# Per-row expert bias on VectorE, an earlier last residual and counted ranks on TensorE in a two-layer cross-attention and mixture-of-experts kernel

## What was changed

The bias no longer goes through TensorE: each expert's bias is loaded from HBM as a row broadcast to 128 partitions, into the place of an `X` block that has been stored, and VectorE adds it to the tile's gathered rows by a slice whose number it reads into a register (`bias_of`, `add_bias`). The one-hot table of the experts, its constants and the split of the bias go. The last batch's residual stands in front of the one-hots of the first six batches instead of behind them. The running sums `chosen` go from VectorE; TensorE makes a pair of products for each batch instead (`ranks_from`), the last pair behind three `keep_warm` products. The last output product has a bank of its own and begins with its high halves. The write of the gather indices goes ahead of two small instructions.

```diff
...
         flat = work.rearrange("p a c -> p (a c)")
         XST = region(0, 2048).rearrange("p (j s k t) -> p j s k t", j=2, s=2, k=KT)
         ys = late.rearrange("p (j n) -> p j n", j=4)
-        onehT = region(2048, TILES * P)
-        ebias = V1w[:, 0:D]
-        ebias_r = region(RD + 4096, 512)
+        ebias = X
         places = region(0, B * P).rearrange("p (b n) -> p b n", b=B)
         before = late[:, 1024:1024 + P]
         ones = late[:, 1024 + P:1024 + 2 * P]
...
         def task_bank(b):
             return bank[7] if b < B - 1 else bank[3]
+
+        def y_bank(b):
+            return bank[7] if b < B - 1 else bank[1]
         def lnbank(t):
             return bank[6 + t % 2] if t < 3 * B else task_bank(t - 3 * B)
...
                 sp.wait_ge(ln_bias, b + 1)
                 sp.dma_start(XR[b * P:(b + 1) * P], XW[:, b, :]).then_inc(xr_stored, 16)
+            def load_bias(b):
+                sp.wait_ge(xr_stored, 16 * (b + 1))
+                sp.wait_ge(ln_T, 3 * B + b + 1)
+                sp.dma_start(ebias[:, b, :], expert_b[NE - 1 - b:NE - b].broadcast_to([P, D])).then_inc(eb_loaded, 16)
+
             XR_AT = {15: 0, 17: 1, 19: 2, 21: 3, 23: 4, 24: 5, 26: 6, 29: 7}
             for n in range(N_EARLY, NE * KT):
                 load_expert(chunk_of(n))
                 if n in XR_AT:
+                    if XR_AT[n]:
+                        load_bias(XR_AT[n] - 1)
                     store_rows(XR_AT[n])
-                if n == 27:
-                    sp.wait_ge(tables_made, 3)
-                    for at in (0, 32):
-                        sp.dma_start(ebias[at:at + NE], expert_b).then_inc(eb_loaded, 16)
+            load_bias(B - 1)
             for k in range(4):
                 sp.wait_ge(out_stored[k], 16 * len(range(k, TILES, 4)))
...
                     table_link(pool.memset(late[:, 1024:1280], 1.0))
                     table_link(pool.affine_select(out=before, in_=ones, compare_op=ALU.is_gt, fill=0.0, base=0,
                                                   pattern=[[1, P]], channel_multiplier=-1))
-                    table_link(pool.memset(ebias, 0.0))
                 first = tasks1(k)[0]
                 if first is not None:
                     ln_power(3 * B + first)
...
             normT_copy(B - 1)
             for n in range(26, 28):
                 expert_high(n)
-            act.wait_ge(eb_loaded, 32)
-            act.copy(ebias_r, ebias).then_inc(eb_hi, 1)
             for n in range((NE - 1) * KT, NE * KT):
                 expert_high(n)
...
                 n = last - first
                 dve.wait_ge(g1_part, CHOICE * last)
                 link(dve.tensor_copy(idxf[:, first:last].unsqueeze(2), idx1[:, first:last, 0:1]))
-                link(dve.tensor_tensor(oneh[:, first:last, :], iota8[:, :].unsqueeze(1).broadcast_to([P, n, NE]),
-                                       idxf[:, first:last].unsqueeze(2).broadcast_to([P, n, NE]), ALU.is_equal))
-                for b in range(first, last):
-                    dve.tensor_tensor(chosen[:, b + 1, :], chosen[:, b, :], oneh[:, b, :], ALU.add).then_inc(chosen_made, 1)
-                    dve.wait_ge(chosen_made, b + 1)
+                dve.tensor_tensor(oneh[:, first:last, :], iota8[:, :].unsqueeze(1).broadcast_to([P, n, NE]),
+                                  idxf[:, first:last].unsqueeze(2).broadcast_to([P, n, NE]), ALU.is_equal
+                                  ).then_inc(chosen_made, n)
             def expert_low(n):
                 c = chunk_of(n)
...
             def residual1(b):
                 dve.wait_ge(y1_mm, b + 1)
-                dve.scalar_tensor_tensor(out=X[:, b, :], in0=task_bank(b), scalar=gate[:, 1:2], in1=X[:, b, :],
+                dve.scalar_tensor_tensor(out=X[:, b, :], in0=y_bank(b), scalar=gate[:, 1:2], in1=X[:, b, :],
                                          op0=ALU.mult, op1=ALU.add).then_inc(y1_acc, 1)
                 dve.wait_ge(y1_acc, b + 1)
                 ln_stats(3 * B + b)
...
             rowsT_low(B - 1)
             expert_low(24)
             expert_low(25)
+            residual1(B - 1)
             one_hots(0, B - 2)
-            residual1(B - 1)
             for b in (B - 2, B - 1):
                 for part in range(CHOICE):
                     choose(b, part)
...
             expert_low(27)
             dve.wait_ge(g1_rank, 1)
-            dve.wait_ge(tables_made, 14)
+            dve.wait_ge(chosen_made, B)
+            dve.wait_ge(tables_made, 9)
             sq = scratch[:, 0:NE * NE].rearrange("p (e f) -> p e f", e=NE)
             link(dve.tensor_tensor(sq, bank[2][:, B * NE:(B + 1) * NE].unsqueeze(2).broadcast_to([P, NE, NE]),
                                    starts.unsqueeze(1).broadcast_to([P, NE, NE]), ALU.is_gt))
...
             link(dve.tensor_tensor(tl, first_slot.unsqueeze(1).broadcast_to([P, TILES, NE]),
                                    tile_starts[:, 0:TILES].unsqueeze(2).broadcast_to([P, TILES, NE]), ALU.is_le))
             link(dve.tensor_reduce(blockf, tl, AX_X, ALU.add))
+            dve.wait_ge(idx_mm, 1)
+            dve.tensor_scalar(idxs[:, 0:TILES], bank[0][:, 96:96 + TILES], float(NOBODY), None, ALU.add).then_inc(idx_made, 1)
             link(dve.tensor_scalar(infof, blockf, -1.0, float(NE + 1), ALU.mult, ALU.add))
             dve.tensor_copy(tile_block[0:1, 0:TILES], infof[0:1, :]).then_inc(blocks_made, 1)
             dve.wait_ge(blocks_made, 1)
-            dve.wait_ge(idx_mm, 1)
-            dve.tensor_scalar(idxs[:, 0:TILES], bank[0][:, 96:96 + TILES], float(NOBODY), None, ALU.add).then_inc(idx_made, 1)
-            dve.tensor_scalar(onehT.rearrange("p (j c) -> p j c", j=TILES),
-                              blockf.unsqueeze(2).broadcast_to([P, TILES, P]), erow, None,
-                              ALU.is_equal).then_inc(onehT_made, 1)
-            dve.wait_ge(eb_hi, 1)
-            dve.tensor_tensor(ebias_r[32:64], ebias[32:64], f32(ebias_r[32:64]), ALU.subtract).then_inc(eb_lo, 1)
             for n in range(28, NE * KT):
                 expert_low(n)
...
                 dve.tensor_tensor(XST[:, j % 2, 1], bank[4 + j % 2].rearrange("p (k t) -> p k t", k=KT),
                                   f32(XST[:, j % 2, 0]), ALU.subtract).then_inc(xs_lo, 1)
+            def bias_of(j):
+                return dve.value_load(tile_block[0:1, j:j + 1], min_val=1, max_val=NE)
+
+            def add_bias(j):
+                dve.wait_ge(gathered[j % ROWS], 16 * (j // ROWS + 1))
+                dve.wait_ge(xn_made, j + 1)
+                dve.scalar_tensor_tensor(out=row_of(j)[:, 0:D], in0=ebias[:, bass.ds(tile_biases[j] + (-1), 1), :].rearrange("p a n -> p (a n)"),
+                                         scalar=gate[:, 3:4], in1=row_of(j)[:, 0:D], op0=ALU.mult, op1=ALU.add
+                                         ).then_inc(eb_added, 1)
+
+            tile_biases = [bias_of(j) for j in range(2)]
             tile_low(0)
             tile_low(1)
+            dve.wait_ge(eb_loaded, 16 * B)
+            add_bias(0)
             for j in range(TILES):
                 dve.wait_ge(e_mm, j + 1)
                 dve.wait_ge(gathered[j % ROWS], 16 * (j // ROWS + 1))
                 if j == 0:
-                    dve.wait_ge(onehT_made, 1)
                     dve.wait_ge(idx_mm, 1)
                     dve.wait_ge(blocks_made, 1)
                 if j >= 4:
                     dve.wait_ge(out_stored[j % 4], 16 * (j // 4))
+                dve.wait_ge(eb_added, j + 1)
                 dve.scalar_tensor_tensor(out=ys[:, j % 4, :], in0=bank[j % 4], scalar=gate[:, 3:4], in1=row_of(j)[:, 0:D],
                                          op0=ALU.mult, op1=ALU.add).then_inc(y_done, 1)
                 if j + 2 < TILES:
                     tile_low(j + 2)
+                    tile_biases.append(bias_of(j + 2))
+                if j + 1 < TILES:
+                    add_bias(j + 1)
         @block.tensor
...
             def rows_out(b):
                 if b == 0:
                     pe.wait_ge(chunk_split, C_REST)
-                pe.wait_ge(o1_lo, b + 1)
-                mm = contract(pe, task_bank(b), [(hilo(OT1[:, b % 2], k), hilo(wout_r, k)) for k in range(KT)])
+                if b < B - 1:
+                    pe.wait_ge(o1_lo, b + 1)
+                    mm = contract(pe, y_bank(b), [(hilo(OT1[:, b % 2], k), hilo(wout_r, k)) for k in range(KT)])
+                else:
+                    pe.wait_ge(o1_hi, b + 1)
+                    for k in range(KT):
+                        for part in range(2):
+                            pe.matmul(y_bank(b), OT1[:, b % 2, 0, k, :], hilo(wout_r, k)[part], start=k == 0 and part == 0, stop=False)
+                    pe.wait_ge(o1_lo, b + 1)
+                    for k in range(KT):
+                        mm = pe.matmul(y_bank(b), OT1[:, b % 2, 1, k, :], hilo(wout_r, k)[0], start=False, stop=k == KT - 1)
                 mm.then_inc(y1_mm, 1)
             def rows_of_X(b):
...
```

(34 more changed lines are left out.)

## The computation

```python
x = x + tanh(g_xattn[0]) * L0_xattn(layernorm(x), ctx_4096, ...)
x = x + tanh(g_ffn[0]) * L0_ffn(layernorm(x), ...)
x = x + tanh(g_xattn[1]) * L1_xattn(layernorm(x), ctx_4096, ctx_4096, ..., mask_SxS2_bk0)   # 8 sequences of 128 rows, width 512
x = x + tanh(g_ffn[1]) * L1_ffn(layernorm(x), ...)

def L1_ffn(x, gate_w, gate_b, expert_w, expert_b):        # 8 experts of 512 x 512
    xf = x.reshape(-1, 512)                               # 1024 rows
    gates = softmax(xf @ gate_w.T + gate_b)
    selected = argmax(gates, axis=-1)                     # one expert for each row
    out = zeros((1024, 512))
    for j in range(8):
        yj = xf @ expert_w[j].T + expert_b[j]
        out = out + where((selected == j)[:, None], yj, 0.0)
    return out.reshape(x.shape)
```

## Baseline

| | |
|---|---|
| time, median of 3 runs | 1058.86 us (1058.48 to 1060.65) |
| profiled execution | 1059.06 us, its span 1057.3 us |
| busy share | PE 97%, PEld 81%, DVE 57%, ACT 48%, POOL 39% |
| chain that ended last, by engine | PE 85%, DVE 6%, ACT 3%, issue 2%, DMA 2%, POOL 1% |

### Its profile

How to read it: one execution, slowest core, us unless ns; L and a number is a source line. 1 busy time by engine, 2 the same in 40 slices (tenths; PEclk the granted TensorE clock), 3 DMA queues, 4 the chain that set the end, 5 groups by cost and what they waited for, 6 DMA issues and landing times.

```text
span 1057.3 us, 15763 instructions
## 1 busy us (share of the span) xinstructions
PE 1025.5 (97%) x5861; PEld 856.9 (81%) x5861; DVE 604.2 (57%) x1045; ACT 509.6 (48%) x1179; POOL 415.3 (39%) x334
## 2 busy tenths in 40 slices
PE   7999989999999999999999999999999999998897
PEld 5888878888888888888888888887888867776686
DVE  6712345554555455554554555775675868997643
ACT  4322255555454555554544554553223457876342
POOL 1500343333333333333333332453611557787253
PEclk9999999999999999999999999999999999999799
DMA  9836632222222222222222222232100211122320
GB/s 290 250 105 193 190 99 90 91 90 90 90 86 78 78 89 91 90 90 91 89 81 75 85 90 91 93 106 70 41 1 16 78 48 51 53 59 73 112 98 22
DMA packets 80698, 97.87 MB, mean 93 GB/s; under 512 B 8670, under 2 KB 43230, under 8 KB 80624
## 3 DMA queue, kind: packets, MB, share of 16 engines
q1 hardware_dynamic: 78224, 92.66, 27.8%
q0 software_dynamic: 2400, 4.21, 1.3%
HBM read 77.70 MB, written 22.81 MB: 95 GB/s over the span
## 4 chain that ended last, share of the span: by engine, by line
PE 85%; DVE 6%; ACT 3%; issue 2%; DMA 2%; POOL 1%; SPq 1%; POOLq 0%; DVEq 0%; ACTq 0%
PE PS L441 23%; PE PS L442 23%; PE PS L443 23%; PE PS L1721 5%; PE PS L2066 4%; PE PS L1894 1%; POOL work L798 1%; PE PS L1907 1%; DVE max L1461 1%; PE PS L1610 1%; DVE work L1454 1%; ACT work L1070 1%; DMA Kscr<-arena 1%; PE PS L1954 1%; PE PS L2031 1%
## 5 line engine op out<-in xcount | busy, mean ns | idle before, releaser
L441 PE MATMUL PS<-arena 128*128 128x512 f32 (+1 forms) x1016 | 373.9, 368 | 12.2 <-DVE arena L1177 7.2
L443 PE MATMUL PS<-arena 128*128 128x512 f32 (+1 forms) x1016 | 369.5, 364 | 0.0
L442 PE MATMUL PS<-arena 128*128 128x512 f32 (+1 forms) x1000 | 363.8, 364 | 0.0
L736 POOL TENSOR_TENSOR work<-work,rinv 128x1024 f32<-128x1024 f32 x64 | 121.2, 1893 | 337.2 <-DVE rinv L1279 337.2
L441 PEld LDWEIGHTS PS<-arena 128*128 128x128 f32 x1016 | 192.3, 189 | 45.4 <-DVE arena L1177 8.8
L443 PEld LDWEIGHTS PS<-arena 128*128 128x128 f32 x1016 | 192.1, 189 | 30.7
L442 PEld LDWEIGHTS PS<-arena 128*128 128x128 f32 x1000 | 189.7, 190 | 27.9
L946 ACT ACTIVATE work<-PS,nmax 128x256 f32<-128x256 f32 x256 | 119.0, 471 | 67.7 <-DVE nmax L1263 67.7
L1263 DVE TENSOR_REDUCE nmax<-PS 128x2 f32<-128x512 f32 x128 | 87.7, 687 | 76.7 <-PE PS L443 76.7
L939 ACT CAST arena_end<-PS 128x512 fp32r<-128x512 f32 x64 | 37.5, 586 | 177.3 <-PE PS L443 177.3
L441 PE MATMUL PS<-arena,arena_end 128*128 128x512 f32 x264 | 109.3, 414 | 0.6 <-DVE arena_end L1272 0.6
(11 more groups left out here) (178 smaller groups left out, 1332.2 us busy)
## 6 DMA issues: line engine op xcount, KB each, us to landing
arena<-Kscr SPq DMA_DIRECT2D x64, 256.0 KB, 3.0
arena<-Vscr SPq DMA_DIRECT2D x64, 256.0 KB, 2.6
raw<-in_Wq SPq DMA_DIRECT2D x32, 256.0 KB, 3.5
Kscr<-arena SPq DMA_DIRECT2D x32, 256.0 KB, 2.8
Vscr<-arena SPq DMA_DIRECT2D x32, 256.0 KB, 2.9
raw<-in_Wo SPq DMA_DIRECT2D x32, 256.0 KB, 3.5
raw<-in_expertT SPq DMA_DIRECT2D x32, 256.0 KB, 2.8
XR<-XW SPq DMA_DIRECT2D x8, 257.0 KB, 3.9
```

The costliest lines, as they stand in the source:

```text
L441: pe.matmul(acc, w[0], m[0], start=first, stop=False)
L442: pe.matmul(acc, w[0], m[1], start=False, stop=False)
L443: return pe.matmul(acc, w[1], m[0], start=False, stop=last)
L736: pool.tensor_tensor(pr, pr, rinv[:, c % 2, :].unsqueeze(2).broadcast_to([P, QUAD, KEYS]), ALU.mult).then_inc(p_norm, 1)
```

## A guess before measuring

TensorE was taken to limit the tile loop, and the last batch's serial chain the stretch ahead of the gather. Terms 3.6 + 0.35 + 0.5, about 4.4 us less, gave 1054.4 us, between 1051.0 and 1058.6.

## On the chip

Run time stayed within half a per cent, down by 0.25%.

| | before | after |
|---|---|---|
| median of 10 runs | 1058.86 us (1056.44 to 1060.84) | 1056.19 us (1055.10 to 1057.85) |
| profiled execution / its span | 1059.06 / 1057.3 us | 1057.29 / 1055.6 us |

The ratio is 0.9975, 95% interval 0.9965 to 0.9985: faster by 2.7 us, where 4.4 us had been forecast.

The account below looks back on a forecast made before the run.

Parts of the forecast that it names:

- Fifteen bias products: Tile loop: 15 bias products removed from TensorE's path at 0.24 us each, about 3.6 us less; called the surest term.
- VectorE has room for one addition more per tile: Tile loop: the addition (0.75 us) makes VectorE's work about 2.3 us plus a register read, under TensorE's 3.2 us.
- Indices written earlier: Ahead of the gather: writing the indices earlier saves about 0.35 us.
- The last residual 2.8 us earlier: Ahead of the gather: waiting for VectorE alone, moved before the one-hots, it starts near 976.3 instead of 979.15.
- The seven rank pairs: Behind the last gate: 28 passes, 3.1 or 6.6 us; front gains about 3 or loses about 2; 0.5 gain taken.

## Afterwards

### Why the prediction was right on faster, and why the gain was smaller

The forecast was 1054.4 us; measured were 1056.19, inside the range and on the faster side. The main cause of the gain is the bias product that left TensorE's tile loop: from the end of tile 1 to the last product the loop took 43.94 us before and 40.97 after. With everything but the bias changed, the kernel took 1059.01 us, beside 1059.48 for the kernel before, and no difference could be shown; with the bias moved as well, 1056.19. In the traces of these two changed kernels the first gather lands 0.10 us apart, counted from the last batch's row sums (VectorE's write of its last heads, from which the times after it are counted here), and the last product ends 2.90 us apart. The other parts of the change gain nothing that could be shown: with the bias alone moved the kernel took 1053.89 us, so they cost 2.3 us on top of it by the medians, and the intervals of the two ratios to before (0.9931 to 0.9958 and 0.9965 to 0.9985) lie apart.

- **Fifteen bias products of 0.24 us, 3.6 us off the path.** The mechanism held, the count did not. From the end of tile 1 to the last product the loop shrank by 2.97 us, 13 tiles at 0.23. Tile 0 gained nothing: its bias product (998.90 to 999.39 before) ran while TensorE waited for ScalarE's copy of the tile, which ended at 999.33, and the next product started at 999.47. Nor did tile 1: 0.24 + 2.86 us before, 0.12 of issue + 3.01 after. The term should have been 3.0.
- **VectorE has room for one addition more per tile.** Right: the addition took 0.755 us, and VectorE kept waiting for TensorE and ScalarE in the loop.
- **Indices written earlier, 0.35 us.** Half of it at the write, nothing behind it. From the ranks to the index write it was 5.42 us and is 5.24; the write now waits 0.27 us for TensorE's index products, which had been hidden behind the two instructions that it passed. But the gather that the write releases then took 4.12 us where it had taken 3.76, so that from the ranks to ScalarE's first step on tile 0 it was 10.43 us and is 10.63. In this case's traces the first gather took 4.12 to 4.26 us in the five kernels with the earlier write and 3.62 to 3.76 in the three without it; no run put this write back alone, so why it took longer stays open.
- **The last residual 2.8 us earlier.** Right, 2.85 us, and the clock stayed up for the last gate: 1.06 us instead of 1.88. But that it waits for VectorE alone, as the prediction had it, would not have held at its new place: in the kernel before, the output products that it adds ended 5.15 us after the row sums, later than the 4.82 at which it now starts. They now end at 4.41. The new order of these products, which had no term in the sum and was not run alone, is thus worth some 0.3 us here, an estimate from these three times.
- **The seven rank pairs, 3.1 us at full clock or 6.6 at the lower in TensorE's queue, for a gain of 3 or a loss of 2 us ahead of the gather; a gain of 0.5 was taken.** Between the two, 4.12 us, since the clock fell in their midst. With the three warming products and the last pair the stretch from gate to ranks is 6.26 us where it had been 3.10, so of 4.1 us won at the gate 0.96 is left at the ranks and 0.76 when the first gather lands. The 0.5 us taken was near that by luck: it stood between two cases, and no row said where the clock would fall. In the trace of the kernel with 27 warming products instead of 20 ahead of the first tile, which come behind the ranks, it fell two pairs earlier, and the ranks came 0.87 us later. With the running sums returned to VectorE the ranks were ready 2.2 us earlier and the kernel took 1054.74 us.
- **What the sum left out: GpSimd.** The bias on TensorE had needed 1.23 us of GpSimd's table writing. It pushed GpSimd's last two subtractions, which split the experts' weights, into the time of a small instruction of VectorE, the conversion of the chosen experts' numbers to fp32 ahead of the one-hots. Moved behind the subtractions in the kernel before, with nothing else changed but the count that the load of the biases waits for, these writes alone gave 1.5 us (1057.43 against 1058.92; ratio 0.9980, interval 0.9970 to 0.9990): the conversion went from 1.24 to 0.16 us. The trace of the kernel before had the 1.24 us for six columns, beside 0.15 for one, and the prediction passed it by. In the whole change this gain is not added to that of the earlier residual, for the residual no longer stands behind the conversion. This is a part of why moving the bias alone is worth more than its loop, and of why the parts do not add up: with the loop's 3.0 us it makes 4.5 of the 5.6 us that the bias alone gave. For the rest no run shows the cause.

With the loop 2.97 us shorter, the landing of the first gather 0.76 earlier and 0.1 at tiles 0 and 1, the two traces give 3.8 us from the last row sums to the last product. The runs give 2.7, with an interval of 1.6 to 3.7 us (1058.86 times 0.0015 and 0.0035). The trace of before is early by 2 us when it comes to the row sums; that of the kernel with only GpSimd's tables moved, whose code is the same up to 970 us, is as late as the changed one's (973.6 us). So such a difference arises without the change, but with one profiled execution each it stays open how it is spread over the runs.

Open as well is the last part of what the front costs on top of the bias. Between the traces of the bias alone and of the whole change the last product ends 1.97 us apart: 0.30 is there at the ranks, 0.58 when the gather has landed, the rest is about tile 0, whose first eight products took 3.57 us at the lower clock in one and 2.13 at the upper in the other. Seven more warming products ahead of the first tile put them at 2.09, but the median stayed (1056.47). So a low clock at tile 0 is seen in the profiled executions, and not shown to decide the time. The further 0.28 us up to the landing lies in the gather itself, 4.12 us against 3.68, whose cause no run shows.

### What to carry to other kernels

A product that leaves a loop saves only in those turns where the engine had no wait to hide it in: count them in the chain, tile by tile. Moving small sums to the matrix engine, in order behind the last step of a serial chain, turns 0.2 us additions into pairs of products with four weight loads each (0.45 us a pair here at the upper clock, 0.85 at the lower) and can give back what an earlier start won. And an instruction that takes eight times as long as its like of nearly the same size (1.24 us for six columns against 0.15 for one, and 0.16 for the same six in every other kernel here) asks for a look at what the other engines were doing just then.

### What the runs showed of the hardware

VectorE's small conversion of 128x6 elements took 1.24 us while GpSimd worked on two 128x512 subtractions, and 0.16 us when they were done; VectorE's own pair of 128x512 subtractions took 2.39 us beside GpSimd's and 1.29 us without. That VectorE and GpSimd share their interfaces to SBUF, and that VectorE's instructions with two SBUF inputs or in a two-port mode contend, is what the Trainium skill says in "GPSIMD Engine Reference", section "Specifications"; the pair of subtractions, with two inputs, agrees with it by these numbers. In which mode the conversion ran, with its one input, no run here shows.

The same instructions of TensorE met the lower clock at different places from kernel to kernel: tile 0's first eight products took 3.51, 3.57 and 3.60 us in three traces, 3.10 in one, and 2.09 to 2.13 in four.
